# A decay product kept in PSUM, layer-norm statistics on GpSimd by a power, and moved x loads, in a fused recurrent-attention and FFN kernel

### What is the reference?

```
mod = (silu(c) @ wmod) -> sa, ca, ga, sb, cb, gb
h = layernorm(x) * (1 + ca) + sa
z = sigmoid(h @ Wg.T + bg)
def step(hs, (x_t, z_t)):                       # 2048 steps in sequence
    return df * hs + (1 - df) * z_t * (x_t - hs @ Wr.T - br)
x = x + ga * (layernorm(y) @ Wo.T + bo)         # y: all states hs
h = layernorm(x) * (1 + cb) + sb
h = gelu(qat_lora(h, W_fc))                     # 1024 -> 4096, 8-bit fake-quantized weights
x = x + gb * qat_lora(h, W_proj)                # 4096 -> 1024
```

### What does the change do?

The product of state and decay is written to PSUM, in the bank that the step's matmuls don't use, and the decay itself is kept there too. The spare matmuls write into the same bank, so they wait until the constant of the step has been formed, and have 192 columns in place of 256. The three layer norms get 1/sqrt(var+eps) from a chain of GpSimd operations that ends in a power, in place of ScalarE's square root and VectorE's reciprocal; the sums over the masked Gram matrix move from VectorE to ScalarE. The x loads are issued at other positions (window position 20 to 29 in place of 60 to 62), with a semaphore for each row. The matmuls of the projection's bias and low-rank rows get a step of their own. All 64 pieces of weight are rounded on GpSimd, each paced by the recurrence.

```diff
-LP_AT, PR_AT, GX_AT, XB_AT = 85, 86, 60, 90
+LP_AT, PR_AT, GX_AT, XB_AT = 85, 86, 20, 90
...
@@ step_vector
-        ve.tensor_tensor(s_dec[:], uv_st[:, prev:prev + 32], dec2[:], op=ALU.mult)
+        dp = 512 * ((t + 1) % 2) + 448
+        ve.tensor_tensor(ps_sc[:, dp + 32:dp + 64], uv_st[:, prev:prev + 32], ps_sc[:, dp:dp + 32], op=ALU.mult)
         ve.drain()
         if t % 128 == 0:
             ve.wait_ge(s_uv, KC * (t // 128 + 1))
-        ve.tensor_tensor(s_cst[:], s_dec[:], uv_st[:, cur:cur + 32], op=ALU.add)
+        ve.tensor_tensor(s_cst[:], ps_sc[:, dp + 32:dp + 64], uv_st[:, cur:cur + 32],
+                         op=ALU.add).then_inc(s_cs, 1)
...
@@ spare_tensor
+        if t:
+            te.wait_ge(s_cs, t)
         for i in range(6):
-            te.matmul(ps_sc[:, o:o + 256], wgT[:, i * 128:(i + 1) * 128], wrT[:, i * 256:(i + 1) * 256],
+            te.matmul(ps_sc[:, o:o + 192], wgT[:, i * 128:(i + 1) * 128], wrT[:, i * 256:i * 256 + 192],
...
@@ statistics
+    def rstd_gpsimd(gp, st):
+        gp.tensor_tensor(st[:, 2:11:8], st[:, 0:9:8], st[:, 0:9:8], op=ALU.mult)
+        gp.drain()
+        gp.tensor_tensor(st[:, 3:12:8], st[:, 1:10:8], st[:, 2:11:8], op=ALU.subtract)
+        gp.drain()
+        gp.tensor_scalar(st[:, 6:15:8], st[:, 3:12:8], EPS, None, op0=ALU.add)
+        gp.drain()
+        return gp.tensor_tensor(st[:, 4:13:8], st[:, 6:15:8], nhalf[:], op=ALU.pow)
...
-    def ln2_rstd_vector(ve, c):
-        ve.wait_ge(s_ad, 2 * (c + 1))
-        ve.reciprocal(sa_[:, 4:13:8], sa_[:, 6:15:8]).then_inc(s_ai, 1)
...
-            sc.activation(st[:, 8 * b + 6:8 * b + 7], st[:, 8 * b + 2:8 * b + 3], AF.Sqrt, scale=-1.0,
-                          bias=st[:, 8 * b + 3:8 * b + 4]).then_inc(sem, 1)
...
+                if po == GS_AT + 4 and w + 1 < NCH:
+                    gate_rstd_gpsimd(gp, w + 1)
+                if 0 <= c < NCH and po == WO_AT + 19:
+                    y_rstd_gpsimd(gp, c)
+                if 0 <= c < NCH and po == LN2_AT + 6:
+                    ln2_rstd_gpsimd(gp, c)
...
@@ gram_mask_vector, gram_sum_vector
-        ve.tensor_scalar(sy_[:, o:o + 1], ps_f[:, 512 * b + 128:512 * b + 129], 1.0 / D, None, op0=ALU.mult)
-        ve.tensor_reduce(sy_[:, o + 7:o + 8], gjunk[:], axis=AX.X, op=ALU.add)
-        ve.drain()
-        ve.tensor_scalar(sy_[:, o + 1:o + 2], sy_[:, o + 7:o + 8], 1.0 / D, None, op0=ALU.mult).then_inc(s_yv, 1)
+    def y_sums_scalar(sc, c, b):
+        o = 8 * b
+        sc.wait_ge(s_gr, 2 * c + b + 1)
+        sc.activation(sy_[:, o:o + 1], ps_f[:, 512 * b + 128:512 * b + 129], AF.Identity, bias=Z, scale=1.0 / D)
+        sc.activation(junk[:, 0:128], gjunk[:, b * 128:(b + 1) * 128], AF.Identity, bias=Z, scale=1.0 / D,
+                      accum_out=sy_[:, o + 1:o + 2])
+        sc.drain().then_inc(s_ys, 1)
...
@@ main_sync
-                if po == GX_AT + 2 and 0 <= c + 1 < NCH:
-                    out_x_sync(sy, c + 1)
+                if po in (GX_AT + 6, GX_AT + 9) and 0 <= c + 1 < NCH:
+                    out_x_sync(sy, c + 1, (po - GX_AT - 6) // 3)
...
@@ main_gpsimd, window 1
                     for g in granules(po - 3):
-                        if g % 2:
-                            round_gpsimd(gp, g)
+                        pace_gpsimd(gp, first(w) + po)
+                        round_gpsimd(gp, g)
...
@@ main_vector, window 1
-                    for g in granules(po - 3):
-                        if g % 2 == 0:
-                            round_vector(ve, g)
...
@@ proj_tensor
-        if j == FC - 1:
-            for b in range(NB):
-                for hh in range(2):
-                    mm = te.matmul(ps_p[:, (2 * b + hh) * 512:(2 * b + hh + 1) * 512],
-                                   spr[:, b * 128:(b + 1) * 128], bprT[:, hh * 512:(hh + 1) * 512],
-                                   start=False, stop=True, skip_group_check=True)
         mm.then_inc(s_pmm, 1)
...
@@ main_tensor
                 if PR_AT <= po < PR_AT + FC:
                     proj_tensor(te, c, po - PR_AT)
+                if po == PR_AT + FC:
+                    proj_lora_tensor(te, c)
```

More of the change, by code:

```diff
@@ L391, in build_program @@
     s_tp = A("s_tp", [128, 514], F32)
-    s_dec = A("s_dec", [128, 32], F32)
     s_cst = A("s_cst", [128, 32], F32)
@@ L407, in build_program @@
     junk = A("junk", [128, D], BF16)
-    gjunk = A("gjunk", [128, 128], F32)
+    gjunk = A("gjunk", [128, 2 * 128], F32)
     sg = A("sg", [128, 16], F32)
@@ L411, in build_program @@
     sa_ = A("sa_", [128, 16], F32)
+    nhalf = A("nhalf", [128, 2], F32)
     qload = h3[:, 0:4096].bitcast(F32)
@@ L415, in build_program @@
     mxc = h3[:, 4096:4352].bitcast(F32)
-    s_ya, s_y, s_mm = S("s_ya"), S("s_y"), S("s_mm")
-    s_gx, s_gd, s_gi, s_gm, s_gn, s_gt, s_ge = (
-        S("s_gx"), S("s_gd"), S("s_gi"), S("s_gm"), S("s_gn"), S("s_gt"), S("s_ge"))
+    s_nh, s_cs, s_ya, s_y, s_mm = S("s_nh"), S("s_cs"), S("s_ya"), S("s_y"), S("s_mm")
+    s_gx = [S(f"s_gx{i}") for i in range(NB)]
+    s_gs, s_gm, s_gn, s_gt, s_ge = S("s_gs"), S("s_gm"), S("s_gn"), S("s_gt"), S("s_ge")
     s_zmm, s_zev, s_u, s_uv = S("s_zmm"), S("s_zev"), S("s_u"), S("s_uv")
@@ L424, in build_program @@
         S("s_red"), S("s_mxd"), S("s_qft"), S("s_qfv"), S("s_qfb"), S("s_qbc"), S("s_gbs"))
[L425 to L429, removed]
+    s_qr, s_wq, s_qtr, s_qev = S("s_qr"), S("s_wq"), S("s_qtr"), S("s_qev")
+    s_xl = [S(f"s_xl{i}") for i in range(NB)]
+    s_xa, s_wo, s_gr, s_ys, s_ym, s_att, s_wev = (
+        S("s_xa"), S("s_wo"), S("s_gr"), S("s_ys"), S("s_ym"), S("s_att"), S("s_wev"))
+    s_as, s_am, s_an, s_xb, s_at, s_ae = (
+        S("s_as"), S("s_am"), S("s_an"), S("s_xb"), S("s_at"), S("s_ae"))
     s_lf, s_sf, s_lp, s_sp = S("s_lf"), S("s_sf"), S("s_lp"), S("s_sp")
-    s_fmm, s_gelu, s_pmm, s_pev, s_om, s_oa, s_out = (
-        S("s_fmm"), S("s_gelu"), S("s_pmm"), S("s_pev"), S("s_om"), S("s_oa"), S("s_out"))
+    s_fmm, s_gelu, s_pmm, s_pl, s_pev, s_om, s_oa, s_out = (
+        S("s_fmm"), S("s_gelu"), S("s_pmm"), S("s_pl"), S("s_pev"), S("s_om"), S("s_oa"), S("s_out"))
     ZS = range(Z_AT, Z_AT + 2 * KC, 2)
@@ L472, in gate_sync, with out_x_sync @@
                 sy.wait_ge(s_gn, g - 1)
-            if g:
-                sy.wait_ge(s_gx, 16 * g)
+            if c:
+                sy.wait_ge(s_gx[b], 16 * c)
             sy.dma_start(xg[:, b * D:(b + 1) * D],
-                         x_d.ap()[b, c * 128:(c + 1) * 128, :]).then_inc(s_gx, 16)
-    def out_x_sync(sy, c):
-        for b in range(NB):
[L480 to L486, removed]
+                         x_d.ap()[b, c * 128:(c + 1) * 128, :]).then_inc(s_gx[b], 16)
+    def out_x_sync(sy, c, b):
+        g, o = 2 * c + b, (c % 2) * 2 + b
+        if c >= 2:
+            sy.wait_ge(s_out, 16 * (g - 3))
+        if c:
+            sy.wait_ge(s_xl[b], 16 * c)
+        sy.dma_start(x1[:, o * D:(o + 1) * D],
+                     x_d.ap()[b, c * 128:(c + 1) * 128, :]).then_inc(s_xl[b], 16)
     def store_sync(sy, c, b):
@@ L597, in x_bias_gpsimd @@
         b, xs, bs = quarter(c, i, h)
-        gp.wait_ge(s_xl, 16 * (2 * c + b + 1))
+        gp.wait_ge(s_xl[b], 16 * (c + 1))
         op = gp.tensor_tensor(x1[:, xs], x1[:, xs], bo_rep[:, bs], op=ALU.add)
@@ L630, in out_add_gpsimd, with nmr_gpsimd, gate_rstd_gpsimd, ln2_rstd_gpsimd @@
             op.then_inc(s_oa, 1)
[L632 to L638, removed]
+    def rstd_gpsimd(gp, st):
[6 more added lines that the diff above has]
+        return gp.tensor_tensor(st[:, 4:13:8], st[:, 6:15:8], nhalf[:], op=ALU.pow)
+    def nmr_gpsimd(gp, st):
+        gp.drain()
+        return gp.tensor_tensor(st[:, 5:14:8], st[:, 7:16:8], st[:, 4:13:8], op=ALU.mult)
+    def gate_rstd_gpsimd(gp, c):
+        gp.wait_ge(s_gs, c + 1)
+        rstd_gpsimd(gp, sg)
+        nmr_gpsimd(gp, sg).then_inc(s_gm, 1)
+    def ln2_rstd_gpsimd(gp, c):
+        gp.wait_ge(s_as, c + 1)
+        rstd_gpsimd(gp, sa_)
+        nmr_gpsimd(gp, sa_).then_inc(s_am, 1)
+    def y_rstd_gpsimd(gp, c):
+        gp.wait_ge(s_ys, 2 * (c + 1))
+        rstd_gpsimd(gp, sy_).then_inc(s_ym, 1)
     def round_gpsimd(gp, g):
@@ L642, in round_gpsimd @@
         gp.wait_ge(s_qld[g % 2], 16 * (g // 2 + 1))
-        if g == 1:
+        if g == 0:
             gp.wait_ge(s_qbc, 1)
-        gp.tensor_scalar(q, q, IFC if g < FC else IPR, RND, op0=ALU.mult, op1=ALU.add).then_inc(s_qrg, 1)
+        gp.tensor_scalar(q, q, IFC if g < FC else IPR, RND, op0=ALU.mult, op1=ALU.add).then_inc(s_qr, 1)
     def main_gpsimd(gp):
-        gate_nmr_gpsimd(gp, 0)
+        gp.wait_ge(s_nh, 1)
+        gate_rstd_gpsimd(gp, 0)
         for e in range(KC):
@@ L728, in scale_vector @@
         ve.drain().then_inc(s_qbc, 1)
[L730 to L734, removed]
     def gram_mask_vector(ve, c, b):
-        o = 8 * b
         ve.wait_ge(s_wo, 2 * c + b + 1)
-        ve.tensor_tensor(gjunk[:], ps_f[:, 512 * b:512 * b + 128], id_f[:], op=ALU.mult)
```

(71 more changed lines are left out.)

8 lines of the change are left out of this document (removed).

### Where does the old version spend its time?

How to read it: one execution, slowest core, us unless ns; L and a number is a source line. 1 busy time by engine, 2 the same in 40 slices (tenths; PEclk the granted TensorE clock), 3 DMA queues, 4 the chain that set the end, 5 groups by cost and what they waited for, 6 DMA issues and landing times.

```text
span 4836.7 us, 204521 instructions; the slowest of 8 cores (4810.5 to 4836.7 us)
## 1 busy us (share of the span) xinstructions
PE 4255.2 (88%) x79418; PEld 2587.4 (53%) x79418; DVE 3374.9 (70%) x16854; ACT 1455.0 (30%) x2453; POOL 732.5 (15%) x1040
## 2 busy tenths in 40 slices
PE   6757777799898989898989999999999998989896
PEld 1235554565555555565656565646565555555554
DVE  1358877777777677777777777777777777777760
ACT  1042055451414151414233231414151414121213
POOL 1201011111202020202111111111111202010102
PEclk9879999999999999999999999999999999999998
DMA  7323347522231414041413132322222231314144
GB/s 210 109 70 122 114 130 207 126 70 83 72 94 49 121 35 135 25 135 36 122 48 113 58 99 72 90 81 77 81 81 86 75 92 52 110 45 117 40 123 157
DMA packets 227369, 454.78 MB, mean 94 GB/s; under 512 B 55664, under 2 KB 56304, under 8 KB 223280
## 3 DMA queue, kind: packets, MB, share of 16 engines
q1 hardware_dynamic: 221312, 416.14, 29.1%
q0 software_dynamic: 5104, 25.55, 1.9%
HBM read 407.56 MB, written 33.55 MB: 91 GB/s over the span
## 4 chain that ended last, share of the span: by engine, by line
PE 47%; DVE 21%; issue 9%; DVEq 7%; DMA 4%; ACT 3%; ACTq 3%; SPq 0%; POOL 0%; POOLq 0%
PE ps_sc L1042 26%; PE ps_p L1171 10%; PE ps_f L1144 9%; DVE s_tp L760 7%; DVE uv_st L763 6%; DVEq L761 5%; DVE s_cst L757 4%; ACTq L887 2%; DVE s_dec L753 2%; DVE h L703 2%; DMA x<-x 1%; PE ps_f L1149 1%; DMA xg<-x 1%; DVEq L767 1%; DMA wring<-wqfc_h 1%
## 5 line engine op out<-in xcount | busy, mean ns | idle before, releaser
L1042 PE MATMUL ps_sc<-wrT,uv_st 128*2 128x256 bf16 x65504 | 2188.4, 273 | 399.3 <-DVE uv_st L763 356.8
L1042 PEld LDWEIGHTS ps_sc<-wrT,uv_st 128*2 128x2 bf16 x65504 | 1421.2, 84 | 1241.8 <-issue 1049.3
L760 DVE STREAM_TRANSPOSE s_tp<-ps_sc 128x160 f32<-128x160 f32 x4094 | 1255.9, 307 | 359.1 <-PE ps_sc L1042 347.2
L763 DVE TENSOR_TENSOR_SCAN uv_st<-s_tp,s_cst 128x10 bf16<-128x10 f32 x8188 | 1046.8, 169 | 323.4 <-issue 27.8
L757 DVE TENSOR_TENSOR s_cst<-s_dec,uv_st 128x32 f32<-128x32 f32 x2047 | 674.0, 329 | 163.0 <-issue 12.9
L1144 PE MATMUL ps_f<-actT,wring 128*128 128x256 bf16 x4096 | 589.8, 275 | 15.6 <-DMA wring<-wqfc_h 13.8
L753 DVE TENSOR_TENSOR s_dec<-uv_st,dec 128x32 f32<-128x32 bf16 x2047 | 410.8, 201 | 179.2 <-issue 12.7
L976 ACT ACTIVATE h<-ps_f,bfc_fm,vecs 128x256 bf16<-128x256 f32 x512 | 289.0, 564 | 817.2 <-PE ps_f L1149 816.7
L1171 PE MATMUL ps_p<-wring,h 128*128 128x512 bf16 x2048 | 525.3, 381 | 1.6 <-DMA wring<-wqpr_h 1.0
L1144 PEld LDWEIGHTS ps_f<-actT,wring 128*128 128x128 bf16 x4096 | 365.8, 98 | 167.0 <-issue 127.5
L1195 PE MATMUL ps_sc<-wrT,wgT 128*128 128x256 bf16 x3150 | 437.4, 275 | 0.0
(11 more groups left out here) (184 smaller groups left out, 2404.6 us busy)
## 6 DMA issues: line engine op xcount, KB each, us to landing
wring<-wqfc_h SPq DMA_DIRECT2D x512, 256.0 KB, 3.3
wring<-wqpr_h SPq DMA_DIRECT2D x512, 256.0 KB, 2.8
h<-W_fc SPq DMA_DIRECT2D x64, 512.0 KB, 4.2
h<-W_proj SPq DMA_DIRECT2D x64, 512.0 KB, 4.3
wmodf<-wmod POOLq DMA_DIRECT2D x24, 1024.0 KB, 7.5
xg<-x SPq DMA_DIRECT2D x32, 512.0 KB, 4.4
x<-x SPq DMA_DIRECT2D x32, 512.0 KB, 4.8
out<-x SPq DMA_DIRECT2D x32, 512.0 KB, 2.9
```

The costliest lines, as they stand in the source:

```text
L760: ve.transpose(s_tp[:, 16 + 32 * k0:16 + 32 * k1], ps_sc[:, o + 32 * k0:o + 32 * k1])
L763: ve.tensor_tensor_scan(uv_st[:, cur + 16 * g + 2 * k0:cur + 16 * g + 2 * k1], s_tp[:, g + 32 * k0:g + 32 * k1 - 15:16], s_cst[:, 16 * g + ...
L1042: mm = te.matmul(ps_sc[32 * j:32 * j + 2, o:o + 256], uv_st[:, yk:yk + 17:16], wrT[:, k * D + 256 * j:k * D + 256 * (j + 1)], start=(k == ...
```

### How long did it take before?

| | us |
|---|---|
| median of 3 runs | 4833.04 (4825.3 to 5134.07) |
| profiled execution, its own time | 4838.24 |
| its span (slowest core) | 4836.7 |
| spans of all cores | 4810.5 to 4836.7 |
| PE busy | 4255.2 (88%) |
| DVE busy | 3374.9 (70%) |
| ACT busy | 1455.0 (30%) |
| POOL busy | 732.5 (15%) |
| L753, state times decay, x2047 | 410.8, mean 201 ns |
| L757, the step's constant, x2047 | 674.0, mean 329 ns |
| L760 waiting for the matmuls of the step | 347.2 |
| L1171, projection matmul 128x512, x2048 | 525.3, mean 381 ns |
| L1195, spare matmul 128x256, x3150 | 437.4, mean 275 ns |

### What did the forecast say?

The prediction took the recurrence's loop of matmuls, transpose and scans to bound the kernel. Its gains summed to 188 us, counted as 175 us for overlap and next limits, giving 4658 us, range 4570 to 4755.

### What happened to the run time?

The edit saved 2.5% of the run time.

The changed kernel takes 4706.71 us (median of 4 runs) against 4829.17 us for the kernel before on the same chip: a ratio of 0.9751, 95% interval 0.9729 to 0.9773, so 2.5% faster, about 122 us.

A forecast was written before the change was run, and what follows sets the result against it.

The forecast's parts named there:

- A quiet step: In the recurrence's loop, transposes stand 2.00 us apart, VectorE has 0.26 us to spare before the matmuls; every step should take that.
- Contention with GpSimd: Beside GpSimd's float32 operations, an operand in PSUM wins 0.13 us in each of 24 to 40 steps in 16 windows: 60 us.
- The halt of the second layer norm: VectorE's 40.0 us halt for ScalarE's square root goes, and the late steps right behind it: 50 us.
- The other two norms and the sums that left VectorE: The other two layer norms and the sums leaving VectorE in four steps a window give perhaps 25 us.
- The bias rows in their own step: A step of their own for the bias rows gives 13 us, estimated at 0.8 us for each of 16 chunks.
- Window 1: VectorE loses 17.9 us of rounding and 14.6 us of idle time in front of it; 25 us should come back.
- The x loads out of the weight stream: Taking the x loads out of the stream of weight loads may give 15 us.
- The way to slower: Product and sum with PSUM over 0.4 us longer, or spare matmuls held back as much: 4945 us; slower by over 2%, chance 0.05.
- possible next limit: Gains overlap and some find a next limit, GpSimd's chain of small operations with ScalarE behind it: 175 us counted, not 188.

### Why was the prediction right in direction and range, and too large in its sum?

The main cause of the 122 us is that two things stopped lengthening the recurrence's loop of 2.00 us; together they make some 90 us of it. First, the product of state and decay and the constant made from it no longer have two inputs in SBUF, so the constant no longer waits for GpSimd: it fell from 0.68 to 0.19 us beside a float32 operation of GpSimd, and such steps from 2.13 to 1.99 us. With this part alone the kernel took 0.9895 of before (0.9859 to 0.9931), and with the product in SBUF again in the changed kernel the 0.68 us and the 2.13 us were back. Second, VectorE no longer halts in the second layer norm, where it had waited 40.0 us in 14 times for ScalarE's square root: putting this alone back made the cores 47 us slower, and this alone, changed in the kernel before, took 42 us off by the distances of the steps (4799 us against 4826 and 4833 us).

The rule behind the first part is one that the Trainium skill states in "SBUF — State Buffer", section "Who interferes with whom": a VectorE instruction with two SBUF inputs contends with a GpSimd instruction that reads SBUF, one with at most one SBUF input outside the two-port modes does not, and the order of issue decides which of the two waits. The traces agree: GpSimd's operation starts 0.1 us ahead, and the constant takes 0.68 us with two inputs in SBUF and 0.19 us with one.

Point by point, forecast against measured (positions are those of the 120 steps of a window; a window counts some 15 times):

- A quiet step takes 2.00 us and is the floor. Right: after the change 105 of the 120 positions lie within 0.06 us of 2.00 on average.
- Contention with GpSimd, 60 us. The mechanism was right, the size 50 us (0.9895 alone; 3.33 us a window when the product went back to SBUF). Of the float32 operations those that add x and a bfloat16 bias cost only 0.02 us a step, not 0.13, though the constant took 0.56 us beside them.
- The halt of the second layer norm, 50 us. The mechanism was right, the size 42 us by the distances of the steps (26 to 35 us by the times) when changed alone, 45 to 47 us when put back.
- The other two norms and the sums that left VectorE, 25 us, a figure for which no row was given. This was the largest miss: 6 us. Positions 10 and 11, with the mask and the sums, won 1.17 us a window, but 0.52 of them belong to the product; the rest is 0.65 us, 10 us. At the gate's chain on GpSimd (positions 8 and 9) 0.26 us a window were lost again, 4 us. No run took this chain back; the timeline of the changed kernel shows how it comes. The chain makes the next operation of GpSimd late, and that one then meets VectorE's scan, which has two SBUF inputs still and takes 0.69 us in place of 0.26:

```profile
1420.22 0.20 POOL L645 TENSOR_TENSOR sg<-sg 128x2 f32<-128x2 f32 x1
1420.44 0.73 POOL L628 TENSOR_TENSOR x<-x,tmpo 128x256 f32<-128x256 f32 x1
...
1420.59 0.69 DVE L765 TENSOR_TENSOR_SCAN uv_st<-s_tp,s_cst 128x10 bf16<-128x10 f32 x2
```

- The bias rows in their own step, 13 us. Positions 117 to 119 won 0.75 us a window, 11 us. No run changed this alone.
- Window 1, 25 us. Measured 19.5 us, of which 5 us belong to the product (with it alone window 1 took 311.0 us, before 316.3). No run changed the rounding alone. All 64 pieces of weight are now rounded on GpSimd, and one that starts late holds up the scan for the whole of its 1.12 us:

```profile
836.88 1.12 POOL L666 TENSOR_SCALAR h<-h,vecs 128x1024 f32<-128x1024 f32 x1 [1.80 <-DMA h<-W_proj]
836.88 1.13 DVE L765 TENSOR_TENSOR_SCAN uv_st<-s_tp,s_cst 128x6 bf16<-128x6 f32 x2
```

- The x loads out of the weight stream, 15 us, again without a row. The size was nearer than the reason. The waits for weights did end (positions 63 to 69 from 1.63 to 0.25 us a window, 21 us), but they did not come back when the loads went back to their old place with a semaphore for each row: then TensorE waited for weights on no core, where in the kernel before it had waited 7 to 13 us on each. Before, one semaphore served both rows, and the queue stood 65 us in all waiting for one x load before it issued the next, with the weight loads behind it. The semaphores were not tried alone. What came with the new place was stalls of TensorE for its own instructions, 1.05 us a window more at positions 18 to 22, 16 us, so about 5 us are left. With the loads at their old place these stalls stand at positions 55 to 69, and the ratio to before was 0.9772 (0.9753 to 0.9791) against 0.9751 (0.9729 to 0.9773), a difference within the intervals.
- The way to slower, product and constant longer by 0.4 us or the spare matmuls held back as much: it did not come. They take 195 and 192 ns, before 201 and 329, and the steps stay at 1.99 us with the spare matmuls waiting for the constant.

So the terms for contention, the halt and the bias rows were near. The term for the small statistics was too high in itself (10 us won where 25 were forecast), and both it and that for the x loads got a new cost, 4 and 16 us, which a sum of removed waits doesn't contain. The prediction named GpSimd's chain as a possible next limit and took only 13 us off for all overlap. The sum forecast 188 us; the measured terms make 50 + 42 + 6 + 11 + 19.5 + 5 = 134 us, with window 1's 5 us of the product in it twice, against 122 us of the medians. Every term was forecast too high and none too low, so the time came out inside the range by its width and not because errors cancelled.

### What carries over to other kernels?

Where a short VectorE operation on the critical loop runs beside GpSimd, look at its duration there and in a quiet place; if it is longer beside GpSimd, moving one of its two inputs to PSUM can free it. Here it did, and the operations took no longer in PSUM than in SBUF. After such a change the operations that still have two SBUF inputs (here the scans) decide when GpSimd may work, so an operation of GpSimd that becomes late is then the cost. Look at what a DMA queue itself waits for: a semaphore shared by two loads held up every load behind them. And a burst that fills the DMA engines can also delay the fetch of instructions, which a table of semaphores and waits doesn't show; whether spreading the loads ends these stalls was not tried.

### What did the runs show of the hardware that was not expected?

TensorE stood still for 1.3 to 2.6 us in most windows, with its input ready, always at the same place modulo 256 of its instruction count (188 to 190), and went on 1.3 to 1.6 us after a 16 KB packet on the instruction queue had landed. In the changed kernel all 11 stalls fell where the DMA engines had been at least 87% busy for 4 us, with loads of x and weights. When the x loads were put back to their old place, most of the stalls moved from positions 18 to 22 of a window to positions 55 to 69. This is counted on the slowest core; on two of the eight cores some 370 records are missing, and the count drifts.

The Trainium skill, "Runtime: NRT & Kernel Launch", section "Instruction fetch mechanics", tells that instructions are refilled in blocks of 256 by a DMA queue that the sequencer drives itself, and calls the cost of a block boundary mostly hidden. The traces agree on the 256 (646 packets for 165489 instructions). On "mostly hidden" the measurement decides: of 508 boundaries of the changed kernel 497 brought no such stall, and beside a burst of loads a boundary cost up to 2.6 us.

GpSimd's power of two elements for each partition took 0.72 us, the other operations of the chain 0.20 to 0.22 us each:

```profile
1444.04 0.22 POOL L638 TENSOR_SCALAR sy_<-sy_ 128x2 f32<-128x2 f32 x1 [0.16 <-issue]
...
1444.41 0.72 POOL L640 TENSOR_TENSOR sy_<-sy_,nhalf 128x2 f32<-128x2 f32 x1
```

With the product in PSUM the halt of the second layer norm cost more than before: 3.41 us a window in the kernel with the product alone changed, and 3.25 us with the norm put back in the changed kernel, against 2.67 us. Why was not tried.
